# Weight quantisation in six pieces, low parts by TensorE and ScalarE, and written-out orders for the first and last pairs

### What does this kernel compute?

```python
def fp4_quant_dequant(x):          # blocks of 16 along the last dim
    scale = max(max|xb| / 6, 1e-12)
    idx = searchsorted(_MID, |xb / scale|)
    return _GRID[idx] * sign(xb) * scale      # grid 0 .5 1 1.5 2 3 4 6

q, k, v = xh @ Wq.T + bq, xh @ Wk.T + bk, xh @ Wv.T + bv   # xh: groups of 32 rows
x = layernorm(x + softmax(q @ k.T) @ v)
h = silu(fq(x) @ fq(w_gate).T) * (fq(x) @ fq(w_up).T)
x = layernorm(x + fq(h) @ fq(w_down).T)
```

### Which lines change?

- Loads and pieces. Each of the three weights is two pieces w = 0..5, each with its own semaphores: for gate and up the first and last three row blocks (768 columns each), for down the two halves of the output rows (704 each). Wq and Wk move to the front of ScalarE's queue; bv is loaded twice onto all partitions by a broadcast load, and the PE and ScalarE steps that spread it are gone. The bias product bqk moves from DVE to GpSimd.
- Fills. Twelve instead of eleven, over five banks (gu_ps's three, ha_ps, dn_ps) by the list WEIGHT_BANK. The low part of the eight gate and up fills is made like that of x: PE subtracts the high part (weight_less_high) and ScalarE copies the rest (weight_low on ScalarE). The four of w_down stay on DVE.
- Waits. Each gate_up of pair 0 waits for its own fills only; exps(a) also waits for probT_ready(a).
- Orders. Each engine has a written-out order for pairs 0 to 1, a loop for the middle (PE and GpSimd p = 2..10, ScalarE 2..11, DVE 3..11), and a written-out order for the rest. All of w_down is quantised before h_mul(0,0), and its fills come earlier. In the loop down_low(p-2,1) stands between gate_up(p,0,0) and (p,0,1), scores right behind v_in, down_high(p-1,0) behind gate_up(p,1,0). In the last pairs gate_up(14) and gate_up(15) run with little between their parts, and down of 13 and 14 comes later.

The core of the diff:

```diff
-        w_loaded = [sem(f"w_loaded{k}") for k in range(3)]
+        w_loaded = [sem(f"w_loaded{w}") for w in range(6)]
+        bv_loaded = sem("bv_loaded")
...
+        def piece(w, buf, per=1):
+            n = HALF * D if w < 4 else I
+            at = w % 2 * n
+            return buf[w // 2][:, at // per:(at + n) // per]
...
+        WEIGHT_BANK = ["gu0", "gu1", "gu2", "ha", "dn", "gu1", "ha", "gu2", "dn", "ha", "dn", "ha"]
...
             for p in range(PAIRS + 2):
-                if has(p + 2):
-                    load(p + 2)
+                if p == 0:
+                    load(2)
+                if has(p + 3):
+                    load(p + 3)
                 if has(p - 2):
                     store(p - 2)
...
+            act.dma_start(wq_sb[:, :, :], Wq.rearrange("(c p) d -> p c d", p=P)).then_inc(qk_loaded, 16)
+            act.dma_start(wk_sb[:, :, :], Wk.rearrange("(c p) d -> p c d", p=P)).then_inc(qk_loaded, 16)
...
+            for t in range(T):
+                act.dma_start(bv_bc[:, t, :], bv.rearrange("(a d) -> a d", a=1).to_broadcast([P, D])).then_inc(bv_loaded, 16)
...
+            def weight_low(w, k):
+                act.wait_ge(w_rest[2 * w + k], 1)
+                for src, _, low in weight_parts(w, k):
+                    last = copy(low, src)
+                last.then_inc(w_low[2 * w + k], 1)
...
+            w_max(0)
+            w_max(1)
+            w_div(1)
+            w_div(0)
+            w_recip(1)
+            w_recip(0)
+            w_unit(0)
+            w_max(3)
+            w_max(2)
+            w_unit(1)
+            w_plus(0)
...
+            def weight_less_high(w, k):
+                pe.wait_ge(w_high[2 * w + k], 1)
+                for src, high, _ in weight_parts(w, k):
+                    last = nc.tensor.matmul(src, negident[:, :], high, start=False, stop=True, skip_group_check=True)
+                last.then_inc(w_rest[2 * w + k], 1)
...
+            for p in range(2, 11):
+                gate_up(p, 0, 0)
+                down_low(p - 2, 1)
+                gate_up(p, 0, 1)
+                hT_in(p - 1, 0)
+                gate_up(p, 0, 2)
+                yT_in(p + 2)
+                v_in(p + 2)
+                scores(p + 2)
+                gate_up(p, 1, 0)
+                down_high(p - 1, 0)
+                gate_up(p, 1, 1)
+                down_low(p - 1, 0)
+                pv_in(p + 2)
+                xqT_in(p + 1)
+                hT_in(p - 1, 1)
+                gate_up(p, 1, 2)
+                x_less_high(p + 1)
+                down_high(p - 1, 1)
+                xT_in(p + 3)
...
+            gate_up(14, 0, 0)
+            gate_up(14, 0, 1)
+            hT_in(13, 0)
+            gate_up(14, 0, 2)
+            gate_up(14, 1, 0)
+            gate_up(14, 1, 1)
+            gate_up(14, 1, 2)
+            down_high(13, 0)
+            down_low(13, 0)
+            hT_in(13, 1)
+            xqT_in(15)
+            down_high(13, 1)
+            x_less_high(15)
+            down_low(13, 1)
+            gate_up(15, 0, 0)
```

The ScalarE order around the first silu, and GpSimd's loop:

```diff
+            xT_out(2)
+            silu_table()
+            wnegs_out(5)
+            variance1(1)
+            weight_low(3, 1)
+            weight_low(3, 0)
+            silu(0, 0)
+            srow_out(2)
+            x1_out(1)
...
+            for p in range(2, 11):
+                mean1(p + 1)
+                add_bv(p + 3)
+                norm1(p + 1)
+                mean2(p - 2)
+                norm2(p - 2)
+                x_unit(p + 1)
+                x_dequant(p + 1)
```

More of the change, by code:

```diff
@@ new lines, in _ @@
+            h_dequant(0, 0)
+            x_max(2)
+            h_recip(0, 1)
+            x_div(2)
+            x_recip(2)
+            h_unit(0, 1)
+            h_low(0, 0)
+            h_plus(0, 1)
+            h_mul(1, 0)
+            x_plus(2)
+            h_max(1, 0)
+            add_shift(3)
+            h_div(1, 0)
+            x_neg(2)
+            score_max(3)
+            h_neg(0, 1)
+            prob_out(3)
+            denominator(3)
+            h_recip(1, 0)
+            h_dequant(0, 1)
@@ new lines, in _ @@
+            h_unit(1, 0)
+            residual1(3)
+            residual2(0, 0)
+            h_mul(1, 1)
+            h_low(0, 1)
+            h_plus(1, 0)
+            h_neg(1, 0)
+            h_dequant(1, 0)
+            residual2(0, 1)
+            x_max(3)
+            h_max(1, 1)
+            x_div(3)
+            h_div(1, 1)
+            h_recip(1, 1)
+            h_low(1, 0)
+            h_unit(1, 1)
+            h_mul(2, 0)
+            x_recip(3)
+            h_max(2, 0)
+            h_plus(1, 1)
@@ new lines, in _ @@
+            h_plus(11, 0)
+            h_neg(11, 0)
+            h_dequant(11, 0)
+            h_div(11, 1)
+            residual2(10, 1)
+            h_recip(11, 1)
+            h_unit(11, 1)
+            x_max(13)
+            x_div(13)
+            h_low(11, 0)
+            x_recip(13)
+            h_mul(12, 0)
+            h_max(12, 0)
+            h_plus(11, 1)
+            h_neg(11, 1)
+            h_div(12, 0)
+            h_recip(12, 0)
+            x_plus(13)
+            x_neg(13)
+            residual2(11, 0)
@@ new lines, in _ @@
+            add_shift(14)
+            score_max(14)
+            prob_out(14)
+            h_unit(12, 0)
+            denominator(14)
+            h_dequant(11, 1)
+            residual1(14)
+            h_mul(12, 1)
+            h_max(12, 1)
+            h_low(11, 1)
+            h_plus(12, 0)
+            h_div(12, 1)
+            h_neg(12, 0)
+            h_dequant(12, 0)
+            residual2(11, 1)
+            h_recip(12, 1)
+            h_low(12, 0)
+            h_unit(12, 1)
+            x_max(14)
@@ new lines, in _ @@
+            x_div(14)
+            x_recip(14)
+            h_mul(13, 0)
+            h_max(13, 0)
+            h_plus(12, 1)
+            add_shift(15)
+            x_plus(14)
+            score_max(15)
+            h_neg(12, 1)
+            x_neg(14)
+            h_div(13, 0)
+            prob_out(15)
+            h_recip(13, 0)
+            denominator(15)
+            h_dequant(12, 1)
+            residual1(15)
+            h_unit(13, 0)
+            residual2(12, 0)
+            h_low(12, 1)
@@ new lines, in _ @@
+            h_plus(13, 0)
+            h_neg(13, 0)
+            h_mul(13, 1)
+            residual2(12, 1)
+            h_max(13, 1)
+            h_dequant(13, 0)
+            x_max(15)
+            h_div(13, 1)
+            h_recip(13, 1)
+            x_div(15)
+            h_unit(13, 1)
+            h_mul(14, 0)
+            h_low(13, 0)
+            x_recip(15)
+            h_plus(13, 1)
+            h_max(14, 0)
+            h_neg(13, 1)
+            x_plus(15)
+            h_div(14, 0)
+            x_neg(15)
@@ new lines, in _ @@
+            h_dequant(13, 1)
+            h_recip(14, 0)
+            h_mul(14, 1)
+            residual2(13, 0)
+            h_unit(14, 0)
+            h_low(13, 1)
+            h_plus(14, 0)
+            h_neg(14, 0)
+            h_max(14, 1)
+            residual2(13, 1)
+            h_div(14, 1)
+            h_recip(14, 1)
+            h_unit(14, 1)
+            h_dequant(14, 0)
+            h_mul(15, 0)
+            h_plus(14, 1)
+            h_low(14, 0)
+            h_neg(14, 1)
+            h_max(15, 0)
@@ new lines, in _ @@
+            h_dequant(14, 1)
+            h_div(15, 0)
+            h_recip(15, 0)
+            h_mul(15, 1)
+            h_unit(15, 0)
+            h_max(15, 1)
+            residual2(14, 0)
+            h_plus(15, 0)
+            h_low(14, 1)
+            h_neg(15, 0)
+            h_div(15, 1)
+            h_dequant(15, 0)
+            h_recip(15, 1)
+            h_unit(15, 1)
+            residual2(14, 1)
+            h_plus(15, 1)
+            h_neg(15, 1)
+            h_low(15, 0)
+            h_dequant(15, 1)
```

988 lines of the change are left out of this document (626 added, 362 removed).

### Where does the old version spend its time?

The page is one execution under the profiler, slowest core; times in us unless marked ns, Lnnn a source line. Parts: engine busy times, 40 slices in busy tenths (PEclk is TensorE's granted clock), DMA queues, the critical chain, the costliest instruction groups (busy, mean ns, idle before and its releaser), DMA issues.

```text
span 395.9 us, 7646 instructions
## 1 busy us (share of the span) xinstructions
PE 351.9 (89%) x2584; PEld 293.1 (74%) x2584; DVE 315.5 (80%) x632; ACT 270.0 (68%) x649; POOL 113.2 (29%) x220
## 2 busy tenths in 40 slices
PE   0977885699999999999999999999999999969562
PEld 0844574478888888888888888888888888858452
DVE  5876764379888888898888888888888888998960
ACT  1555466637696969696969696969696969645242
POOL 1105113211424242424242424242424242311021
PEclk9865697989999999999999999999999999999976
DMA  6410001000010101010101010101010100000000
GB/s 214 137 28 26 0 3 26 0 2 2 1 56 2 53 2 55 2 55 0 55 2 56 0 55 0 55 2 53 2 55 1 55 0 28 2 26 2 28 27 26
DMA packets 11848, 11.83 MB, mean 30 GB/s; under 512 B 1185, under 2 KB 11554, under 8 KB 11810
## 3 DMA queue, kind: packets, MB, share of 16 engines
q1 hardware_dynamic: 10992, 11.08, 8.9%
q10 hardware_dynamic: 818, 0.27, 0.3%
HBM read 7.15 MB, written 4.19 MB: 29 GB/s over the span
## 4 chain that ended last, share of the span: by engine, by line
PE 72%; DVE 4%; issue 4%; ACT 2%; POOL 1%; ACTq 0%; POOLq 0%; DVEq 0%
PE gu_ps L939 31%; PE dn_ps L939 15%; PE yt_ps L939 11%; PE ha_ps L1065 4%; PE xt_ps L939 3%; PE hv_ps L939 3%; PE xt_ps L1024 2%; PE hv_ps L1065 2%; PE xt_ps L967 1%; PE xt_ps L1034 1%; DVE ham L745 1%; DVE hq L778 1%; DVE hv L771 1%; DVE hv L766 1%; DVE h L740 1%
## 5 line engine op out<-in xcount | busy, mean ns | idle before, releaser
L939 PE MATMUL gu_ps<-wgu_hi,xqT_hi 128*128 128x512 f32 (+1 forms) x192 | 65.0, 420 | 2.9 <-issue 2.9
L939 PE MATMUL gu_ps<-wgu_hi,xqT_lo 128*128 128x512 f32 (+1 forms) x192 | 58.3, 386 | 0.0
L939 PE MATMUL gu_ps<-wgu_lo,xqT_hi 128*128 128x512 f32 (+1 forms) x192 | 58.0, 384 | 0.0
L939 PEld LDWEIGHTS gu_ps<-wgu_hi,xqT_lo 128*128 128x128 f32 x192 | 36.8, 194 | 6.1
L939 PEld LDWEIGHTS gu_ps<-wgu_lo,xqT_hi 128*128 128x128 f32 x192 | 36.6, 192 | 6.0
L436 ACT ACTIVATE hT_hi<-ha_ps 128x512 fp32r<-128x512 f32 x32 | 19.1, 598 | 31.1 <-PE hv_ps L1065 31.1
L373 POOL TENSOR_TENSOR xq<-xv,xnegs 128x512 f32<-128x512 f32 x16 | 20.7, 1293 | 66.9 <-issue 62.1
L939 PEld LDWEIGHTS gu_ps<-wgu_hi,xqT_hi 128*128 128x128 f32 x192 | 30.4, 195 | 7.1 <-issue 3.1
L939 PE MATMUL yt_ps<-xT,A_sb 128*128 128x256 f32 x128 | 34.1, 414 | 1.1 <-DVE y L703 1.1
L939 PE MATMUL dn_ps<-wdT_hi,hT_hi 128*128 128x256 f32 x192 | 32.0, 304 | 1.9 <-ACT hT_hi L436 1.9
L939 PEld LDWEIGHTS dn_ps<-wdT_hi,hT_hi 128*128 128x128 f32 x192 | 27.6, 195 | 3.8 <-ACT hT_hi L436 3.1
(11 more groups left out here) (122 smaller groups left out, 813.9 us busy)
## 6 DMA issues: line engine op xcount, KB each, us to landing
x_in<-in_L_attn_x SPq DMA_DIRECT2D x16, 256.0 KB, 2.9
out<-o_sb SPq DMA_DIRECT2D x16, 256.0 KB, 2.1
wn<-in_L_ffn_w_down SPq DMA_DIRECT2D x1, 704.0 KB, 8.5
wn<-in_L_ffn_w_gate SPq DMA_DIRECT2D x1, 640.0 KB, 4.7
wn<-in_L_ffn_w_up SPq DMA_DIRECT2D x1, 640.0 KB, 7.5
wq_sb<-in_L_attn_Wq SPq DMA_DIRECT2D x1, 256.0 KB, 5.8
wv_sb<-in_L_attn_Wv ACTq DMA_DIRECT2D x1, 256.0 KB
wk_sb<-in_L_attn_Wk SPq DMA_DIRECT2D x1, 256.0 KB, 6.5
```

Of the source, the lines that this page charges most:

```text
L939: return nc.tensor.matmul(dst, lhsT, rhs, start=start, stop=stop)
```

### What were the times without the change?

| | us |
|---|---|
| median of 3 runs | 399.96 (399.75 to 402.13) |
| profiled execution, its own time | 397.71 |
| its span, first to last instruction | 395.9 |

### What happened to the run time?

Run time went down by 6.3%.

The changed kernel takes 374.61 us (median of 4 runs, 372.98 to 378.46) against 399.86 for the kernel before in the same job: ratio 0.937, 95% interval 0.932 to 0.942, so 6.3% faster. The forecast was 380.5 with 372 to 391. The profiled execution took 374.85 us, its span is 373.0 (before 395.9).

A forecast was written before the change was run, and what follows sets the result against it. PE was taken to bound the middle, waits the head, DVE's chain on h the tail. Span 395.9 + 0.4 - 15.4 + 0 - 4.5 = 376.4, time 378.2; the same 19.5 off the median 400.0 gives 380.5, range 372 to 391.

The forecast's parts named there:

- Head up to h_mul(0,0): Start of the kernel to the first h_mul: no gain, h_mul(0,0) at 57 us against 56.6, bounds 53 to 61.
- The hand walk: Head: the new order followed step by step with the old durations, ending with h_mul(0,0) at 57.1 us.
- the start of A: Head: A's matmuls start at 8.3 us instead of 8.9, with Wq and Wk on ScalarE's queue; not reaching the sum.
- From there to pair 3: First h_mul to pair 3's gate_up: 49 us instead of 64.4, so 15.4 less, with PE needing 48 and DVE 46.
- The loop: Nine middle pairs: PE-bound, 19.88 us each again, so 0 gain, with -1.8 to +3 for the nine.
- The swapped wait of v_in: Loop: v_in(p+2) follows yT directly and needs h_low(p-1,0), counted 6.5 against 6.7 us into the pair: 0.2 left.
- Rival (d): Loop: long GpSimd steps block DVE, +1.1 us in each of nine pairs if all three hit, 390 us; chance 0.05.
- Rival (e): Loop: add_bv waits for a late load of x and holds norm1, v_in and PE; slower, over 400 us; chance 0.05.
- The tail: Pair 12 to the end: 4.5 us less than 96.0, DVE's work running without a gap; bounds -1 to -7.5.
- case (a): Whole kernel: the forecast itself holds, 376 to 385 us; chance 0.50.
- case (c): Whole kernel, better: 53 in the head, -1.8 in the loop, -6 in the tail, 373 us; chance 0.15.
- Rival (b): Head: its order starves as waits pass on, 61 there and 54 for the next stage, 389 to 391 us; chance 0.22.

The follow-up runs named there:

- e1: The changed kernel with the order of the kernel before on all engines from pair 12 on; 383.93 us.
- e2: The kernel before up to pair 1, then the changed kernel's loop and tail; 395.63 us.
- e3: The changed kernel with the eight low parts of gate and up back on DVE, no subtraction for them on PE; 373.71 us.
- e4: The kernel before with spare matmuls into free banks in PE's large waits of the head and the end; 394.28 us against 399.66.
- e11: The changed kernel with w_down's four fills as one clump again, behind gate_up(0,1,2) and h_max(0,1); 381.91 us.
- e12: The changed kernel with v(2) and yT(2) made right in front of scores(2), behind gate_up(0,1,0); 377.10 us.
- e9: The kernel before with ScalarE's yT_out(2) moved in front of the exp table load and xabs_out(1); 398.11 us.
- e10: e9 plus w_down's three fills made in iteration 0, in banks free then, instead of in iteration 1; 394.39 us.
- e5: The changed kernel with h_low(p-1,0) in front of x_max(p+1) and x_div(p+1) in DVE's loop; ratio 0.945 to the kernel before.

### Why was the prediction right, and where a term was off?

**What bounds it.** Held. The loop is PE's; the head loses by waits, the tail by the chain on h. e1 and e2 take the two ends apart. e1 gives the tail 8.5 us in place of the window's 5.5; e2 takes back the head's 17 us and comes to h_mul(12,0) 4.4 us later than the kernel before.

**Head up to h_mul(0,0): +0.4 forecast, -0.3 measured.** The hand walk was near the trace at every step for the reasons given: w_up there at 12.99 (12.2 forecast), residual1(0) 25.93 (27.5), x_max(0) 31.83 (33.0), w_dequant(3) 40.12 (41.9), residual1(1) 45.94 (47.0), w_plus(5) 47.97 (49.1), x_max(1) 54.17 (55), h_mul(0,0) 56.25 (57.1). The last wait of the walk, x_max(1) for x1(1) on ScalarE, is the largest in the trace too (3.58). The closeness is partly luck: with the same instructions up to there, residual1(0) starts anywhere from 25.58 to 28.69 in the profiles of six kernels. Wrong was the start of A, 8.3 against 9.52: it waits for bk, which is issued behind Wq and Wk. From the rule of the Trainium skill that the prediction named (DMA: Bandwidth & Descriptors, "Issuing engines are not separate DMA queues") it had read that A would hardly start before 8.9. A did not, but that is no test of the rule, since bk held it. Wk itself was there at 6.3 instead of 8.9: issued 1.2 us earlier, and 5.1 us under way instead of 6.5, with other loads in front of it. The saving was more than the issue time, and how much of it is the second issuer's and how much the order's, no run divides. As forecast, the term reached nothing. The count of work moved off DVE was right (38.2 us forecast, 38.3 measured), and idle: e3.

**From there to pair 3: -15.4 forecast, -17.1 measured.** The sum said PE 48.2 and DVE 46.3 and took 49 as the length; the window shows PE 46.1, DVE 43.7 and a length of 47.3. PE's share of waits was forecast as one of 0.8 and came as 0.58 and 0.38, v_in(3) waiting for h_low(0,0) as said. Two pieces were mis-sized. DVE has 2.6 us less in it than the 46.3 carried over; 1.2 of them are pair 1's x_max group, which the prediction added to the head and did not take out here. And PE has 2.1 us less than its 48.2. The low clock, put at 3.9 us of PE's work, was about right: taking it away in the kernel before (e4) shortens the stage by 4.3. Where PE's 2.1 come from stays open. The mechanism named, that w_down's four steps no longer stand in a row in front of h_plus(0,0), is the largest single one: 5.0 us by e11. v(2) and yT(2) ahead are 2.4 by e12. If the two add, they leave 9.3 of the 16.7 us. e9 and e10 come from the other side and reach 6.1, with overlap. The rest is probably in pair 1's chain (x_max(1) in front of h_mul(0,0); the waits of 2.31 and 1.83 in e10), and in the order of prob, pv and ScalarE's steps; that is read from the profiles, no run has it alone, so its shares stay open. No run takes back the six pieces or the new order of the loads either, so what they give the head by themselves is not shown.

**The loop: 0, measured 0.** 178.9 us in both. The swapped wait of v_in is there (h_low ends at 170.46, v_in starts at 170.61, 1.91 us behind yT) and its size is the 0.2 us forecast (v_in stands 1.73 us behind yT where it waits for nothing, at 89.04); e5 took it away and the period stayed. Rival (d), GpSimd on DVE, does happen: h_div took 1.05 us beside the xq product instead of 0.18, and DVE's busy time grew by 8.2 us over nine pairs. It gives nothing away, since 163.6 is still under 178.9. The stretched h_div ends at 157.96 and the product beside it at 157.92, as if it ran only when the product was done. The other way round, add_bv, which starts 0.1 us into a DVE product of 0.90 us at 160.45, took 1.95 us, 0.7 more than the mean before. The section of the Trainium skill cited with the rival (SBUF — State Buffer, "SBUF: two separate sides") has the lock against GpSimd for two kinds of DVE instruction, one with two SBUF inputs and one in a 2-port perf mode. h_div has one input; if it was the lock that held it, it was of the second kind, whose mode no view here shows. By that lock one of the two waits for the whole of the other, and the ends 157.92 and 157.96 agree. Rival (e) did not come: the load of x is issued at 156.63 and add_bv starts at 160.57, 3.9 us later, with 2.9 needed.

**The tail: -4.5 forecast, -5.5 measured.** h_mul(14,0) comes 46.3 us into it (45 forecast) and h_dequant(15,1) ends at 79.2, the forecast number, by two misses that cancel: it starts 1.3 us later, and from there to the end of h_dequant(15,1) are 32.9 us instead of 34.0. DVE is busy in 31.9 of them, so "without a gap" held but for 1 us. The extra microsecond is in the end chain: 11.3 us from h_dequant(15,1) to the end instead of 12.7 (in the earlier trace rows's window 12.8), where 0.5 had been thought possible. PE comes to it warm, since it waits no more than 1.5 us at a time in the 20 us before: the last 18 matmuls of down take 0.97, 0.86 and 0.86 us by six, against 1.65, 1.48 and 1.12 in the kernel before. e4 puts a number on this without any change of order: spare matmuls in the old waits also give 11.3. But the term as a whole was taken from a profile of before in which the old tail ran well. Three other profiles with the old tail (e1, e9, e10) take 91.2 to 91.4 us for it against 89.0, by the low clock behind the 3.2 us wait; against them the new tail is worth 8.3 to 8.5.

**Sum.** 376.4 forecast for the span, 373.0 measured: 0.7 of the 3.4 in the head, 1.7 in the second stage, 1.0 in the tail. The median, 374.6, lies between case (a), 376 to 385, and case (c), 373, and inside the range. By its mechanism it is (a): of (c)'s three parts only the tail's came nearly (-6, measured -5.5), while the head stayed at 56 instead of 53 and the loop at 0 instead of -1.8. Rival (b) did not happen: no wait of the walk grew. The median is 5.9 below the forecast and not 3.4, since the forecast carried the kernel before's 2.3 us between profiled and other runs over to the changed one, which showed none (374.85 against 374.61). Those 2.3 us are as much as the old tail takes longer in the other profiles than in the one of before. That they are the same thing fits, but is not shown, as the other runs of before have no profile.
